# Routing each token to its two experts, in place of computing all eight experts for every token

## What was changed

Each batch's tokens are ranked per expert on the chip: a matmul with a triangle of ones counts the tokens ahead of each one, VectorE makes row numbers ("slots") and the expert of each tile of 128 rows. GpSimd scatters every token's row by indirect DMA to its two slots in an HBM buffer that was zeroed earlier (16 transfers of 128 rows per batch). SyncE fetches tiles of that buffer in pairs; each of 23 tiles per batch is turned, multiplied by the weights of one expert (chosen by a number that TensorE loads into a register), turned again, taken through the down weights, and stored to a second HBM buffer. GpSimd gathers the two result rows of each token (16 transfers per batch) and VectorE adds them, weighted, to x plus the shared expert. The shared expert stays dense. The first batch's projection, norm and gate all move into the attention's last items, and the loop over chunks goes.

```diff
+TOP = 2
+NJ = (T * TOP + EXPERTS * (P - 1)) // P
+NPAIR = (NJ + 1) // 2
+XRING, ERING = 4, 3
...
+        sent, made = ([nc.dram_tensor(f"{name}{b}", (NJ * P, C), F32, kind="Internal").ap() for b in range(NB)]
+                      for name in ("sent", "made"))
...
-        def chunks(eng, body):
-            body(0, False, True)
-            with eng.Fori(1, NC - 1) as c:
-                body(c, True, True)
-            body(NC - 1, True, False)
...
+            def stage(self, m):
+                nc.gpsimd.tensor_tensor(first_ysts[m % 2], y_of(m, 0), y_of(m, 1), ALU.add).then_inc(self.s_yst, 1)
+            def scatter(self, b, t):
+                for k in range(TOP):
+                    nc.gpsimd.indirect_dma_start(
+                        sent[b][:, :], bass.IndirectOffsetOnAxis(ap=slot_of(b, k, t), axis=0),
+                        xres[:, b * TPB + t, :], None).then_inc(self.s_sent[b], 16)
...
+            def beside(self, pe, i, s):
+                if (i, s) in ((4, 8), (4, 10)):
+                    self.project(pe, 0, (8, 10).index(s))
+                if (i, s) in ((5, 2), (5, 4)):
+                    self.project(pe, 1, (2, 4).index(s))
+                if (i, s) in ((6, 3), (6, 7), (6, 8), (6, 9)):
+                    self.turn(pe, 0, (3, 7, 8, 9).index(s))
+                if (i, s) in ((6, 10), (6, 11)):
+                    self.logits(pe, 0, (10, 11).index(s))
...
+            def rank(self, pe, b):
+                if b == 0:
+                    pe.wait_ge(self.s_const, 16 * 3)
+                pe.wait_ge(self.s_chosen, b + 1)
+                nc.tensor.matmul(ps[:, 7, 0:8 * (TPB + 1)], before[:, :], chosen[:, :, :].rearrange("p t e -> p (t e)"),
+                                 start=True, stop=False)
+                for t in range(TPB):
+                    last = nc.tensor.matmul(ps[:, 7, 8 * (t + 1):8 * (TPB + 1)].rearrange("p (t e) -> p t e", e=EXPERTS),
+                                            everyone[:, :], chosen[:, t:t + 1, :].to_broadcast([P, TPB - t, EXPERTS]),
+                                            start=False, stop=t == TPB - 1)
+                last.then_inc(self.s_rank, 1)
...
+                pick = small[:, 5, 48:64].rearrange("p (t m) -> p t m", t=TPB)
+                vec.tensor_copy(pick, idx.rearrange("p (t e) -> p t e", t=TPB)[:, :, 0:TOP])
+                k.then(vec.tensor_tensor(self.col(2), top[:, :, 0], top[:, :, 1], ALU.add))
+                k.then(vec.reciprocal(self.col(2), self.col(2)))
+                vec.tensor_tensor(weight[:, b, :, :], top[:, :, 0:TOP],
+                                  self.col(2).rearrange("p (t o) -> p t o", o=1).to_broadcast([P, TPB, TOP]), ALU.mult)
+                for m in range(TOP):
+                    last = vec.tensor_tensor(picked[:, m, :, :], iota8[:, None, :].to_broadcast([P, TPB, EXPERTS]),
+                                             pick[:, :, m:m + 1].to_broadcast([P, TPB, EXPERTS]), ALU.is_equal)
+                k.then(last)
+                vec.tensor_tensor(chosen[:, 0:TPB, :], picked[:, 0, :, :], picked[:, 1, :, :], ALU.add
+                                  ).then_inc(self.s_chosen, 1)
+            def route(self, dve, b):
+                k, vec = self.gate, nc.vector
+                if b == 0:
+                    dve.wait_ge(self.s_const, 16 * 3)
+                dve.wait_ge(self.s_rank, b + 1)
+                length, end, begin = (counts[:, m, :] for m in range(3))
+                k.then(vec.tensor_scalar(length, ps[:, 7, 8 * TPB:8 * TPB + 8], 1 / P, 63.5 / P, ALU.mult, ALU.add))
+                k.then(vec.tensor_scalar(length, length, 1.5 * 2.0 ** 23, None, ALU.add))
+                k.then(vec.tensor_scalar(length, length, -1.5 * 2.0 ** 23, float(P), ALU.add, ALU.mult))
+                k.then(vec.tensor_tensor(sums8, upto, length[:, None, :].to_broadcast([P, EXPERTS, EXPERTS]), ALU.mult))
+                k.then(vec.tensor_reduce(end, sums8, AX.X, ALU.add))
+                k.then(vec.tensor_tensor(begin, end, length, ALU.subtract))
+                k.then(vec.tensor_tensor(place, ps[:, 7, 0:64].rearrange("p (t e) -> p t e", t=TPB),
+                                         begin[:, None, :].to_broadcast([P, TPB, EXPERTS]), ALU.add))
+                for m in range(TOP):
+                    last = vec.tensor_tensor(placed[:, m, :, :], picked[:, m, :, :], place, ALU.mult)
+                k.then(last)
+                k.then(vec.tensor_reduce(slot, placed[:, :, :, :].rearrange("p k t e -> p (k t) e"), AX.X, ALU.add))
+                vec.tensor_copy(slots[:, b, :], slot).then_inc(self.s_routed, 1)
+                k.then(vec.tensor_tensor(past, tile_at, end[0:1, None, :].to_broadcast([1, NJ, EXPERTS]), ALU.is_ge))
+                k.then(vec.tensor_reduce(expert, past, AX.X, ALU.add))
+                vec.tensor_scalar(expert_of[0:1, b, 0:NJ], expert, float(EXPERTS - 1), None, ALU.min
+                                  ).then_inc(self.s_tile, 1)
...
+            "shared": [(sg, a["sg"].rearrange("(k p) n -> p k n", p=P)),
                        (su, a["su"].rearrange("(k p) n -> p k n", p=P)),
-                       (wd, a["wd"].rearrange("e p n -> p e n")),
                        (sd, a["sd"].rearrange("(k p) n -> p k n", p=P))],
+            "routed": [(wgu[:, kk, :].rearrange("p (e n) -> p e n", e=EXPERTS),
+                        a["wgu"].rearrange("e (k p) n -> p k e n", p=P)[:, kk]) for kk in range(2)] +
+                      [(wd.rearrange("p (e n) -> p e n", e=EXPERTS), a["wd"].rearrange("e p n -> p e n"))],
...
+            NQ = NB * NPAIR
...
+                def fetch(q):
+                    b, j, n = pair(q)
+                    if j == 0:
+                        sp.wait_ge(moe.s_sent[b], 16 * TOP * TPB)
+                    if q >= XRING:
+                        sp.wait_ge(*s_turned(q - XRING + 1))
+                    sp.dma_start(xg[:, q % XRING, 0:n, :], sent[b].rearrange("(j p) n -> p j n", p=P)[:, j:j + n, :]
+                                 ).then_inc(s_fetched[q % XRING], 16)
+                def keep(q):
+                    b, j, n = pair(q)
+                    sp.wait_ge(*s_eo(q + 1))
+                    sp.dma_start(made[b].rearrange("(j p) n -> p j n", p=P)[:, j:j + n, :], eo[:, q % ERING, 0:n, :]
+                                 ).then_inc(s_kept[q % ERING], 16)
...
+                for q in range(XRING):
+                    fetch(q)
+                for q in range(NQ):
+                    keep(q)
+                    if q + XRING < NQ:
+                        fetch(q + XRING)
...
+                pool.wait_ge(s_zeroed, 16 * NB)
+                for b in range(NB):
+                    pool.wait_ge(moe.s_routed, b + 1)
+                    alone(pool)
+                    for t in range(TPB):
+                        moe.scatter(b, t)
+                for b in range(NB):
+                    for r in range(ERING):
+                        pool.wait_ge(s_kept[r], stored((b + 1) * NPAIR, r))
+                    alone(pool)
+                    for t in range(TPB):
+                        for k in range(TOP):
+                            nc.gpsimd.indirect_dma_start(got[b][:, t, k, :], None, made[b][:, :],
+                                                         bass.IndirectOffsetOnAxis(ap=slot_of(b, k, t), axis=0)
+                                                         ).then_inc(s_got[t // 2], 16)
...
+                for q in range(NQ):
+                    if q + 1 < NQ:
+                        keep_xgT(q + 1)
+                    if q >= 1:
+                        keep_hT(q - 1)
+                    if q == 1:
+                        moe.exp(act, 1)
+                    routed_silu(q)
+                    if q >= 1:
+                        keep_out(q - 1)
+                keep_hT(NQ - 1)
+                shared_silu(4)
+                keep_out(NQ - 1)
+                for n in range(2 * NU + 1, 4 * NU):
+                    shared_silu(n)
...
-                def body(c, before, behind):
-                    for e in range(NE):
-                        pe.wait_ge(s_h, FIRST + NE * c + e - 1)
-                        if isinstance(c, int) and c == 0 and e == 1:
-                            bank_free(pe)
-                            pe.wait_ge(gates_of.s_shift, FIRST + 1)
-                        for m, (we, ws) in enumerate(((wg, sg), (wu, su))):
-                            for kk in range(2):
-                                w = (we[:, kk, e * P:(e + 1) * P] if e < EXPERTS else
-                                     ws[:, kk, (e - EXPERTS) * P:(e - EXPERTS + 1) * P])
-                                last = nc.tensor.matmul(ps[:, 4 + 2 * (e % 2) + m, :], w, xT[:, kk, :],
-                                                        start=kk == 0, stop=kk == 1)
...
+                def turn(q):
+                    b, j, n = pair(q)
+                    pe.wait_ge(s_fetched[q % XRING], 16 * (q // XRING + 1))
+                    if q >= 2:
```

(255 more changed lines are left out.)

570 lines of the change are left out of this document (248 added, 322 removed).

## The computation

```python
scores = softmax(einsum('th,eh->te', xf, gate_w))
topk_w, topk_i = top_k(scores, 2)
topk_w = topk_w / sum(topk_w)
cw = zeros_like(scores).at[arange(T)[:, None], topk_i].add(topk_w)
g = einsum('th,ehi->eti', xf, wg)            # 8 experts, 256 -> 128
u = einsum('th,ehi->eti', xf, wu)
eo = einsum('eti,eih->eth', silu(g) * u, wd) # 128 -> 256
y = einsum('te,eth->th', cw, eo)
shared = silu(xf @ sg) * (xf @ su) @ sd      # 256 -> 256 -> 256
x = layernorm(x + y + shared)
```

## Where the time went without the edit

| | |
|---|---|
| time, median of 3 runs | 801.15 us (797.81 to 803.65) |
| span of the profiled execution | 798.3 us |
| PE busy | 743.9 us (93%) |
| DVE busy | 402.3 us (50%) |
| ACT busy | 395.3 us (50%) |
| POOL busy | 174.3 us (22%) |
| DMA, mean over the span | 45 GB/s |
| chain of waits: PE | 65% |
| of it L2109 (gate and up) and L2134 (down) | 17% and 9% |

### Its profile

One profiled execution on the slowest core, in us unless ns is written; L12 is line 12 of the kernel. 1 busy time (PEld: TensorE's weight loads), 2 busy tenths in 40 slices (PEclk: granted clock), 3 DMA queues, 4 the chain that ended last, 5 costly groups with the idle time before them and its releaser, 6 DMA issues.

```text
span 798.3 us, 10995 instructions
## 1 busy us (share of the span) xinstructions
PE 743.9 (93%) x3831; PEld 332.2 (42%) x3831; DVE 402.3 (50%) x984; ACT 395.3 (50%) x519; POOL 174.3 (22%) x194
## 2 busy tenths in 40 slices
PE   5998889999989789897999999989999999999996
PEld 2656222224323535342222222324466457448345
DVE  1578225334767787965133333465432842652525
ACT  1245858886778153453888888773121130120110
POOL 0012534443232222145244223231200200000000
PEclk9997789999999799999899999999999999999999
DMA  8401242332220000022444555470000000000000
GB/s 278 120 0 30 54 82 37 53 56 37 40 38 1 1 0 14 0 40 49 79 81 82 83 83 83 78 200 1 0 1 0 28 0 1 26 0 0 26 1 27
DMA packets 32276, 36.15 MB, mean 45 GB/s; under 512 B 7956, under 2 KB 21009, under 8 KB 32065
## 3 DMA queue, kind: packets, MB, share of 16 engines
q1 hardware_dynamic: 32217, 35.41, 21.7%
HBM read 12.54 MB, written 2.10 MB: 18 GB/s over the span
## 4 chain that ended last, share of the span: by engine, by line
PE 65%; DVE 13%; SPq 10%; ACT 5%; issue 4%; DMA 2%; POOL 1%; DVEq 0%; ACTq 0%; POOLq 0%
PE ps L2109 17%; PE ps L1303 13%; PE ps L1286 11%; PE ps L2134 9%; ACT probs L1373 3%; SPq L1024 3%; PE ps L1683 3%; SPq L999 2%; SPq L1031 2%; PE ps L400 2%; DVE stats L291 1%; PE ps L649 1%; PE ps L1670 1%; DVE raw L1206 1%; PE ps L2119 1%
## 5 line engine op out<-in xcount | busy, mean ns | idle before, releaser
L1373 ACT ACTIVATE probs<-ps 128x1024 f32<-128x1024 f32 (+1 forms) x320 | 276.0, 965 | 66.2 <-PE ps L1286 66.0
L1286 PE MATMUL ps<-ops_mem 99*128 99x512 bf16 (+3 forms) x768 | 167.5, 340 | 13.5 <-issue 6.7
L1303 PE MATMUL ps<-probs,vstat 128*32 128x512 f32 (+3 forms) x1536 | 168.9, 513 | 9.2 <-DVE raw L1206 7.4
L2109 PE MATMUL ps<-ops_mem,parts_mem 128*128 128x512 f32 x320 | 147.1, 605 | 1.0 <-DVE probs L2161 1.0
L1389 POOL TENSOR_SCALAR_AFFINE_SELECT probs<-probs 128x512 f32<-128x512 f32 x128 | 84.8, 663 | 223.1 <-ACT probs L1373 222.4
L1286 PEld LDWEIGHTS ps<-ops_mem 99*128 99x128 bf16 x768 | 58.1, 99 | 166.5 <-ACT probs L1373 86.1
L1206 DVE COPY raw<-ps 128x512 f32<-128x512 f32 x32 | 22.1, 691 | 167.4 <-PE ps L1303 167.2
L2055 ACT ACTIVATE ops_mem<-ps 128x512 f32<-128x512 f32 x40 | 23.9, 597 | 142.9 <-PE ps L2109 142.9
L2109 PEld LDWEIGHTS ps<-ops_mem,parts_mem 128*128 128x128 f32 x320 | 58.9, 191 | 68.4 <-issue 66.0
L2134 PE MATMUL ps<-parts_mem,probs 128*128 128x256 f32 x320 | 70.5, 380 | 0.0
L2134 PEld LDWEIGHTS ps<-parts_mem,probs 128*128 128x128 f32 x320 | 60.3, 190 | 8.4 <-issue 0.5
(11 more groups left out here) (191 smaller groups left out, 723.6 us busy)
## 6 DMA issues: line engine op xcount, KB each, us to landing
ops_mem<-parts_mem SPq DMA_DIRECT2D x276, 64.0 KB
ops_mem<-parts_mem SPq DMA_DIRECT2D x66, 32.0 KB
yT<-in_xT SPq DMA_DIRECT2D x4, 512.0 KB, 7.9
xres<-in_x SPq DMA_DIRECT2D x1, 2048.0 KB, 14.6
out<-ops_mem SPq DMA_DIRECT2D x3, 512.0 KB, 2.9
rope<-in_rope SPq DMA_DIRECT2D x1, 1024.0 KB, 6.8
parts_mem<-in_wg SPq DMA_DIRECT2D x2, 512.0 KB, 5.0
parts_mem<-in_wu SPq DMA_DIRECT2D x2, 512.0 KB, 6.9
```

The source lines that it names most:

```text
L1286: last = nc.tensor.matmul(ps[:, bank, o:o + CH - lo], kT[0:KDIM, buf, h if kh == GH else 0, kt * P:(kt + 1) * P], qT[0:KDIM, buf, h, c * C ...
L1303: last = nc.tensor.matmul(ps[32 * h:32 * h + 32, AV, lo:CH], vstat[:, i % 2, kt, h if kh == GH else 0, :], probs[:, s % PRING, h, 0:CH - l ...
L1373: nc.scalar.activation(o, banks, ACT.Exp, scale=score_scale).then_inc(s_exp, 1)
L2109: last = nc.tensor.matmul(ps[:, 4 + 2 * (e % 2) + m, :], w, xT[:, kk, :], start=kk == 0, stop=kk == 1)
```

## A guess before measuring

The prediction took TensorE to bound the kernel from 547 us to the end. Attention to 552 us, front 38, batches 60 and 52, shared-expert products 7 and the end 36 gave 745 us, 8 times in 10 between 700 and 795.

## On the chip

The kernel now needs 4.5% less time.

| | before | after |
|---|---|---|
| time, median of 4 runs | 799.91 us (797.81 to 803.65) | 764.62 us (758.76 to 766.12) |
| ratio, 95% interval | | 0.9549 (0.9517 to 0.9582) |
| span of the profiled execution | 798.3 us | 757.0 us |
| PE busy | 743.9 us | 653.4 us |
| last matmul of the attention to the end | 251.3 us | 214.7 us |

The kernel is 35 us faster. The tail is the time from the attention's last matmul to the end. Its busy times in three stretches: the front (projection, half of the shared expert, routing), the 24 pairs of tiles, the end (the other half of the shared expert, norm, output).

The account below looks back on a forecast made before the run.

Parts of the forecast that it names:

- the dense experts: Eight routed experts' float32 matmuls on TensorE, 128 of 512 columns and 128 of 256: 168 us, in line.
- The pairs: 24 pairs of tiles: 3.3 us of TensorE work, estimated 4.3 us a pair, 52 us a batch.
- handoffs and register loads: Handoffs between engines and two register loads on TensorE, counted in raising a pair from 3.3 to 4.3 us.
- the blocks of indirect transfers in line: Three blocks of sixteen indirect transfers on GpSimd, in line: 1.35 us each, 22 us a block.
- The end itself: Two shared-expert products before the last down product, 7 us; last store, gathers, weighted sums, norm, output, 36 us.
- front: After the attention: rank, route, a scatter and first fetch, beside 31 us of TensorE projection and shared expert: 38 us.
- an attention counted some 10 us too long: The attention takes over the first batch's front and was forecast to end near 552 us.
- The way to slower that it named: GpSimd builds indirect transfers row by row at 2.7 us; three blocks add 65 us, 810 us; slower overall: 0.10.

## Looking back

### Why the prediction was right in its sum and wrong in where the time goes

**The outcome in one line.** The change takes 168 us of matmuls of the eight dense experts out of a tail (from the attention's last matmul to the end) of 251 us, in which TensorE was busy for 243, and the tail is shorter by 36.6 us only. The rest came back as 96.5 us for 24 pairs of tiles, 31.8 us that came with the 64 indirect transfers, and 3.1 us at the front (projection, routing, half of the shared expert) and the end (its other half, norm, output) (-168 + 96.5 + 31.8 + 3.1 = -36.6). The main cause of the gain being no larger than 35 us, beside the pairs, is those transfers: while a row of sixteen runs, TensorE's finished-signals reach ScalarE late. With all 64 left out the kernel took 730.3 us against 764.6, its tail 182.9 us against 214.7, and the gain was twice as large.

**What was removed.** The prediction priced the dense experts at 168 us, all in line. The tails agree with that: 251.3 - 168 leaves 83 us for the rest, and the front and the end without transfers take 86.4.

**The pairs.** It forecast 4.3 us a pair from 3.3 us of TensorE work, handoffs and register loads. Without the transfers a pair takes 4.0 us. The size was near, the reason was not: with the fetch of the pair four ahead issued before the wait for the running pair's result, a pair takes 3.25 us and the kernel without transfers 713.0 us in place of 730.3. So the handoffs and the two register loads (0.3 us each in the trace) are all but hidden: TensorE was busy for 75.6 of the 77.3 us. The 0.75 us is the HBM trip, which stands in a loop because the fetch waits in SyncE's queue behind a store that waits for the running pair. In the kernel without transfers a fetch of 256 KB lands 2.65 to 2.9 us after its issue in most of the chain that ended last. The Trainium skill says in "DMA: Bandwidth & Descriptors", section "Anatomy of one DMA — SWDGE (gpsimd) path", that a DMA issued by GpSimd has a fixed cost of about 2.0 us, most of it the receipt of the last write, beside its bytes. By its fit for such DMAs an estimate for these bytes is 2.6 us; the fetches here are SyncE's, and their 2.65 to 2.9 us are close to it.

**The step that failed: the blocks of indirect transfers in line.** The prediction put sixteen transfers at 22 us and had three such blocks in the sum: a scatter in the front, a second one that ends 8 us behind the first batch's pairs, and a gather at the end. The size is right, 20 us (one every 1.26 us), but here none of them stands in the chain that ended last. The first ends at 572 us, while TensorE still works at the shared expert to 583. The last transfer of the second lands at 635.4 us, and the fetch that needs it is issued at 641.5, since the pairs ahead of it were late themselves. The last block runs from 720 to 740 beside the other half of the shared expert and the norm, and the end of the kernel lasts 49.7 us with gathers and 47.5 without. The end itself was mis-sized: 47.5 us without any gathers, where the forecast less its block of gathers leaves 21. The same rows moved by plain transfers of GpSimd, 8.7 us for sixteen, gave 733.8 us, 3.5 above none at all.

**What stood in their place** is the late signals. TensorE ended a pair's down product at 628.85 us and ScalarE, idle, took it at 636.85; seven such waits of 2.3 to 7.4 us add to 34 us, about what leaving the transfers out gave back (32 us by the tails, 34 by the medians). In these runs they came only with a long row of indirect transfers: plain ones of the same bytes, issued by GpSimd or by SyncE, had none, and indirect ones in rows of four or one at a time had none over 0.9 us. The first late signal that ScalarE met was due 7.5 to 16 us behind a row's start. Spacing the transfers does not pay here, as the blocks then do come into line: rows of four took 759.8 us, with TensorE idle for 12 us before the second batch, and one at a time took 836.5 us. After each long wait the granted clock is down as well: TensorE stood still from 622.65 to 626.78 us, and the clock is 0.5, the 1.2 GHz level, from 626.3 to 629.7, where a pair's down product takes 2.07 us and not the 1.03 it takes at the full 2.4 GHz. The mean granted clock over the pairs is 0.90 against 0.96 without the transfers.

**The sum.** Forecast and measured, from the attention's end: front 38 and 45.6 us, pairs 112 and 119.4, end 43 and 49.7; the attention ended at 542 us, not 552. That adds to 757 us for the profiled execution, and the median is 764.6. So 745 us came within 20 us, inside the range of 700 to 795, by luck in good part: transfers counted in line that were hidden and an attention counted some 10 us too long stood against signals held up that the sum did not have and an end that was too short. The way to slower that it named, transfers at 2.7 us each, did not come about, at 1.26.

**What stays open.** What in a long row of indirect transfers holds TensorE's signals is not shown. Nor is the 32 us split between the late signals and the transfers themselves, as no run has rows of sixteen indirect transfers with signals in time. With rows of four the second scatter landed at 642.3 us and TensorE stood for 12 us; an estimate from this for a landing at 635.4 is that some 5 us would have been in line there, had the signals been in time. The plain rows differ from the indirect ones in two things, in kind (fixed rows, no row numbers to read) and in length (8.7 us against 20), so a plain row as long as 20 us might do the same; this was not tried.

### What to carry to other kernels

Sparse routing pays by the difference between the dense work and the longest chain that moves rows, not by the ratio of the matmuls: look for what each tile waits on beside its products, here a fetch queued behind a store. Where a prefetch and a store share an issue queue, put the prefetch ahead of the wait for the running result; that alone was worth 17 us in the kernel without transfers. When an engine is released with no producer that just ended, compare its start with the end of what it read: a gap of several us in the signal itself, and not in any engine, points at what runs beside it.

### What the runs showed of the hardware that was not expected

- While sixteen indirect transfers in a row run (0.96 us each, one every 1.26), finished-signals of TensorE arrived up to 12 us late (666.52 to 678.58), then several together (four within 0.2 us at 636.83 to 637.02). The longest wait of ScalarE that came of it was 7.4 us. VectorE's signal of the end of a norm at 569.63 came at 572.55.
- An indirect scatter of 128 rows of 1 KB takes GpSimd 0.96 us and, issued alone, lands 2.4 us after its issue, a gather 2.8 to 2.9; a plain transfer of the same rows takes GpSimd 0.55 us.
- Waiting for each landing raises the step from one transfer to the next from 1.26 to 2.7 and 2.9 us (means of the two rows) for scatters and to 3.1 and 3.3 us for gathers.
- A register load of the expert's number on TensorE's queue takes 0.3 us (0.59 at most in 594 to 619 us); in the kernel whose chain is TensorE alone, with two such loads a pair, TensorE was busy for 75.6 of the pairs' 77.3 us.
